# Attention a's output projection and the first FFN in one program

### Which function is being tuned?

```python
x = x + _L0_attn_a_ref(_layernorm(x), Wqkv, Wo)      # ends in: o @ Wo
x = x + _L0_ffn_ref(_layernorm(x), w_fc, w_proj)
...
def bitlinear(x, w):                 # w: sign(round(w / gamma)) * gamma
    xn = layer_norm(x)
    return einsum('bsd,od->bso', absmax_quant(xn), ternarize_weights(w))
h = gelu(bitlinear(x, w_fc))         # 256 -> 1024
return bitlinear(h, w_proj)          # 1024 -> 256
```

### What does the change do?

The two programs become one, `output_and_ffn`, with no barrier between them. The ten steps of the finish keep their order on each engine, and in chosen steps work of FFN tiles 0 to 2 is placed behind the step: on TensorE the turn of `x` tiles 0, 1 and 2 and `fc` of tiles 0 and 1, on ScalarE their copies and all of tile 0 but its hidden copies, on VectorE the clips and the scales. The scales are computed in two parts of four tiles. The finish now has one bank for its turned tile instead of two and one for the projection instead of two (bank 3, then bank 7, which it shares with the turned tile); the other banks hold `fc`'s outputs and a ring of three for turns. `wo_lo` is computed on GpSimd instead of VectorE. The Gelu table is loaded at the start, and the loads for attention b are issued at the start of the joint program. Buffers that both stages need are laid out anew.

```diff
--- before.py
+++ after.py
@@ -887,104 +887,6 @@
...
+def output_and_ffn(nc, ctx, k, name, beside):
 
 
 
     s = Stage(ctx, nc, name)
+    STEPS = NT + 2
+    ring = [("o", 0), ("o", 1), ("o", 2), ("x", 0), ("o", 3), ("o", 4), ("x", 1), ("o", 5), ("o", 6), ("o", 7), ("x", 2),
+            ("h", 0, 0), ("h", 0, 1)]
+    for t in range(3, NT + 2):
+        if t < NT:
+            ring.append(("x", t))
+        ring += [("h", t - 2, 0), ("h", t - 2, 1)]
+    place = {x: n for n, x in enumerate(ring)}
+
+    def o_tok():
+        return k.ps[:, 7, :].rearrange("p (h w) -> p h w", w=2 * HD)
+
+    def y_bank(t):
+        return k.ps[:, 3 if t < 4 else 7, 0:D]
...
 
+            def turn_out(t):
+                if t >= 1:
+                    pe.wait_ge(s("normal"), t)
+                if t == 7:
+                    pe.wait_ge(s("x_new"), 5)
+                for g in range(4):
+                    ins = pe.transpose(k.ps[:, 7, g * P:(g + 1) * P], k.oT[:, t // 4, g, (t % 4) * P:(t % 4 + 1) * P], k.ident[:, :])
+                ins.then_inc(s("out"), 1)
+
+            def project(t):
+                if t == 0:
+                    pe.wait_ge(s("w_hi"), 1)
+                    pe.wait_ge(s("w_lo"), 1)
+                pe.wait_ge(s("hi"), o_turn(t) + 1)
+                pe.wait_ge(s("lo"), o_turn(t) + 1)
+                if t >= 4:
+                    pe.wait_ge(s("normal"), min(t + 3, NT))
+                if t >= 1:
+                    pe.wait_ge(s("x_new"), t)
+                for a in range(KO):
+                    for m, (part, w) in enumerate(((0, k.wo_hi), (1, k.wo_hi), (0, k.wo_lo))):
+                        ins = pe.matmul(y_bank(t), k.o_hl[:, t % 2, part, a, :], w[:, a, :],
+                                        start=(a == 0 and m == 0), stop=(a == KO - 1 and m == 2))
+                ins.then_inc(s("y"), 1)
+
...
+            for i in range(STEPS):
+                if i < NT:
+                    turn_out(i)
+                if 1 <= i < NT + 1:
+                    pe.wait_ge(s("normal"), i)
+                    turn(o_turn(i - 1), k.on[:, (i - 1) % 2, :], KO)
+                if i >= 2:
+                    project(i - 2)
+                if i == 3:
+                    turn_x(0)
+                if i == 5:
+                    fc(0)
+                    turn_x(1)
+                if i == 8:
+                    fc(1)
+                    turn_x(2)
+            turn_hidden(0)
+            for t in range(3, NT + 3):
+                if t < NT + 1:
-                    proj(t - 3)
+                    turn_x(t)
+                if t < NT + 2:
+                    turn_hidden(t - 2)
+                proj(t - 3)
...
+            act.activation(k.wo_hi[:, :, :], k.w_o[:, :, :], ACT.Copy).then_inc(s("w_hi"), 1)
+            act.activation(k.warm[:, :], k.ones[:, 0:1], ACT.Gelu)
+            for i in range(1, NT + 1):
+                hi_out(i - 1)
+                if i == 3:
+                    hi_x(0)
+                if i == 5:
+                    hi_x(1)
+                if i == 6:
+                    gelu(0)
+                if i == 7:
+                    centre(0)
+                if i == 8:
+                    hi_x(2)
+                    square(0)
+            gelu(1)
+            centre(1)
+            hi_hidden(0)
+            square(1)
+            for t in range(3, NT + 4):
                 if t >= 4:
                     act.wait_ge(s("proj"), t - 3)
                     act.activation(k.o_raw[:, t - 4, :], k.ps[:, 7, 0:D], ACT.Copy).then_inc(s("o_raw"), 1)
...
         @block.gpsimd
         def _(pool):
+            pool.wait_ge(s("w_hi"), 1)
+            pool.tensor_tensor(k.wo_lo[:, :, :], k.w_o[:, :, :], k.wo_hi[:, :, :].bitcast(F32), ALU.subtract).then_inc(s("w_lo"), 1)
             for t in range(2, NT + 1):
                 if t < NT:
+                    pool.wait_ge(s("x_stat"), t + 1)
                     pool.tensor_scalar(k.xn[:, t, :], k.x[:, t, :], k.mv[:, t, 0:1], None, ALU.subtract).then_inc(s("x_centred"), 1)
                 if t >= 3:
...
             def x_all(t):
 
                 xc = k.xn[:, t, :]
+                dve.wait_ge(s("x_stat"), t + 1)
                 c.step(dve.tensor_scalar(xc, k.x[:, t, :], k.mv[:, t, 0:1], None, ALU.subtract))
...
+            def scale(tiles):
+                dve.wait_ge(s("x_stat"), tiles.stop)
+                ffn_norm(dve, c, k, tiles).then_inc(s("scale"), 1)
...
+            for i in range(STEPS):
+                if i < NT:
+                    normalise(i)
+                if 1 <= i < NT + 1:
+                    lo(o_turn(i - 1), k.o_hl[:, (i - 1) % 2], KO, 0)
+                if i >= 2:
+                    add(i - 2)
+                if i == 2:
+                    x_all(0)
+                if i == 3:
+                    lo_x(0)
+                    x_all(1)
+                if i == 5:
+                    scale(slice(0, 4))
+                    lo_x(1)
+                if i == 6:
+                    x_max(2)
+                if i == 8:
+                    hidden_clip(0)
+                    lo_x(2)
+                    x_max(3)
+            lo_hidden(0)
+            hidden_clip(1)
+            lo_x(3)
+            x_max(4)
+            hidden_clip(2)
+            scale(slice(4, NT))
+            lo_hidden(1)
+            for t in range(4, NT + 2):
                 if t < NT:
-                    lo(x_turn(t), k.xqT[:, t % 3], KO, 0)
-                if t == 0:
-                    ffn_norm(dve, c, k).then_inc(s("scale"), 1)
-                    x_max(2)
...
+
+        out_a, row_a = sb("out_a", [P, 4, S]), sb("row_a", [P, 2, D])
+        k.oT = out_a[:, :, :].rearrange("p a b -> p (a b)").rearrange("p (u g n) -> p u g n", u=2, g=4)
+        k.w_o = row_a
...
+            k.w_vo = out_a[:, 0:2, :].rearrange("p a b -> p (a b)").rearrange("p (g d) -> p g d", d=D)
...
+            k.c_tok = out_a[:, 3, 0:NT * KVL].rearrange("p (t n) -> p t n", n=KVL)
...
+                    k.wo_hi, k.wo_lo = sb("wo_hi_a", [P, KO, D], F32R, f), sb("wo_lo_a", [P, KO, D], F32R, f)
+                    k.on, k.o_hl = sb("on_a", [P, 2, D], F32, f), sb("o_hl_a", [P, 2, 2, KO, P], F32R, f)
+                    k.rden = sb("rden_a", [P, 2, NH], F32, f)
+                    output_and_ffn(nc, ctx, k, "f1", LoadB(ctx, nc, k, io))
```

More of the change, by code:

```diff
@@ L887, in _ @@
                     out_side(*divmod(i, SIDES))
[L890 to L985, removed]
@@ L994, in ffn_norm, with o_turn @@
     return dve.tensor_scalar(k.sc_fc[:, tiles], k.rstd[:, tiles], k.gamma[:, 0:1], None, ALU.mult)
-def ffn(nc, ctx, k, name, out=None, beside=None):
+def output_and_ffn(nc, ctx, k, name, beside):
     s = Stage(ctx, nc, name)
+    STEPS = NT + 2
[10 more added lines that the diff above has]
+        return k.ps[:, 3 if t < 4 else 7, 0:D]
     def x_turn(t):
-        return t + 2 * max(0, t - 2)
+        return place[("x", t)]
     def hidden_turn(t):
-        return min(t + 3, NT) + 2 * t
+        return place[("h", t, 0)]
+    def o_turn(t):
+        return place[("o", t)]
     def dst(buf, part, w, b0):
@@ L1036, in fc @@
                 pe.wait_ge(s("lo"), x_turn(t) + 1)
-                if t >= 2:
+                if t == 1:
+                    pe.wait_ge(s("x_new"), 4)
+                elif t >= 2:
                     pe.wait_ge(s("gelu"), t - 1)
@@ L1049, in proj @@
                     pe.wait_ge(s("o_raw"), t)
+                else:
+                    pe.wait_ge(s("x_new"), NT)
                 for f in range(FO):
@@ L1054, in proj, with turn_x, turn_hidden @@
                 ins.then_inc(s("proj"), 1)
-            for t in range(NT + 3):
-                if 1 <= t < NT + 1:
+            def turn_x(t):
+                if t < 2:
+                    pe.wait_ge(s("x_clip_dve"), t + 1)
+                else:
+                    pe.wait_ge(s("x_clip"), t - 1)
+                turn(x_turn(t), k.xn[:, t, :], KO)
+            def turn_hidden(t):
+                pe.wait_ge(s("h_clip"), t + 1)
+                for c in range(2):
+                    turn(hidden_turn(t) + c, k.hc[:, t % 2, c * BANK:(c + 1) * BANK], 4)
+            for i in range(STEPS):
[17 more added lines that the diff above has]
+                if t < NT + 1:
                     fc(t - 1)
                 if t < NT:
[L1060 to L1069, removed]
-                    proj(t - 3)
+                    turn_x(t)
+                if t < NT + 2:
+                    turn_hidden(t - 2)
+                proj(t - 3)
         @block.scalar
         def _(act):
-            act.activation(k.warm[:, :], k.ones[:, 0:1], ACT.Gelu)
             def hi(n, buf, w, b0):
@@ L1078, in hi, with hi_x, hi_hidden, hi_out @@
                 act.activation(dst(buf, 0, w, b0), k.ps[:, 4 + n % 3, 0:w * P], ACT.Copy).then_inc(s("hi"), 1)
-            for t in range(NT + 4):
+            def hi_x(t):
+                hi(x_turn(t), k.xqT[:, t % 3], KO, 0)
+            def hi_hidden(t):
+                for n, buf, b0 in chunks(t):
```

(121 more changed lines are left out.)

13 lines of the change are left out of this document (removed).

### What did one profiled run look like?

One profiled execution on the slowest core, in us unless ns is written; L12 is line 12 of the kernel. 1 busy time (PEld: TensorE's weight loads), 2 busy tenths in 40 slices (PEclk: granted clock), 3 DMA queues, 4 the chain that ended last, 5 costly groups with the idle time before them and its releaser, 6 DMA issues. The chain is left out here.

```text
span 734.3 us, 13454 instructions
## 1 busy us (share of the span) xinstructions
PE 655.5 (89%) x5004; PEld 468.3 (64%) x5004; DVE 476.0 (65%) x956; ACT 420.2 (57%) x865; POOL 182.8 (25%) x157
## 2 busy tenths in 40 slices
PE   3999889998759879979999999999999998968895
PEld 1655433332647756657777777777777776767775
DVE  5666878893877765644646565656556566457766
ACT  2557756777168831246556564746565565534684
POOL 4001211112043000036261516143352502224300
PEclk9999979999989999969999999999999999998998
DMA  3000120000093020101010100000000100000001
GB/s 129 1 2 2 47 73 2 2 2 1 1 299 124 1 76 16 29 0 29 2 30 1 29 1 17 16 15 16 17 16 1 29 2 1 1 1 0 1 1 58
DMA packets 11836, 20.06 MB, mean 27 GB/s; under 512 B 2684, under 2 KB 9084, under 8 KB 11644
## 3 DMA queue, kind: packets, MB, share of 16 engines
q1 hardware_dynamic: 11356, 18.34, 8.6%
q10 hardware_dynamic: 416, 0.85, 0.3%
HBM read 13.56 MB, written 1.05 MB: 20 GB/s over the span
## 5 line engine op out<-in xcount | busy, mean ns | idle before, releaser
L226 DVE TENSOR_REDUCE nmax<-banks 128x1 f32<-128x256 f32 (+7 forms) x128 | 96.7, 755 | 104.6 <-PE banks L179 104.6
L177 PE MATMUL banks<-k_hl,q_hl 128*128 128x512 f32 (+3 forms) x576 | 137.6, 366 | 6.5 <-DVE q_hl L1966 5.1
L252 ACT ACTIVATE prob_b<-banks,nmax 128x256 f32<-128x256 f32 (+7 forms) x128 | 94.8, 740 | 76.2 <-DVE nmax L226 74.7
L177 PEld LDWEIGHTS banks<-k_hl,q_hl 128*128 128x128 f32 x576 | 96.9, 192 | 35.1 <-issue 15.8
L758 DVE TENSOR_REDUCE nmp<-banks 128x2 f32<-128x1024 f32 (+3 forms) x96 | 87.8, 953 | 19.8 <-PE banks L647 14.1
L188 PE MATMUL banks<-ident,prob_b 128*128 128x128 f32 x576 | 85.4, 275 | 0.3 <-ACT pT_b L244 0.3
L244 ACT ACTIVATE pT_b<-banks 128x512 f32<-128x512 f32 (+2 forms) x96 | 52.0, 542 | 56.0 <-PE banks L188 54.3
L201 PE MATMUL banks<-pT_b,c_tok 128*64 128x128 f32 x1152 | 77.0, 278 | 0.6 <-DVE oT_b L234 0.5
L854 ACT ACTIVATE pT_a<-banks 128x512 f32<-128x512 f32 (+3 forms) x136 | 58.4, 482 | 29.9 <-PE banks L671 29.1
L201 PEld LDWEIGHTS banks<-pT_b,c_tok 128*64 128x64 f32 x1152 | 61.6, 136 | 11.1 <-issue 10.1
L1933 POOL TENSOR_TENSOR qs<-xn,cos 128x512 f32<-128x512 f32 x28 | 35.8, 1278 | 130.7 <-ACT xn L1912 130.1
(11 more groups left out here) (302 smaller groups left out, 1162.0 us busy)
## 6 DMA issues: line engine op xcount, KB each, us to landing
qs<-xn SPq DMA_DIRECT2D x28, 128.0 KB, 2.3
wT<-in_w_heads_turned SPq DMA_DIRECT2D x1, 3072.0 KB
w_ob<-in_L_attn_b_W_o SPq DMA_DIRECT2D x1, 2048.0 KB
xn<-in_w_fc_turned SPq DMA_DIRECT2D x1, 1024.0 KB, 5.4
tok<-in_w_proj_turned SPq DMA_DIRECT2D x1, 1024.0 KB, 9.0
w_idx<-in_L_attn_b_W_idx SPq DMA_DIRECT2D x1, 1024.0 KB, 5.0
out<-x SPq DMA_DIRECT2D x8, 128.0 KB, 1.8
w_qkv<-in_L_attn_a_Wqkv ACTq DMA_DIRECT2D x1, 768.0 KB, 5.6
```

Source lines behind the costliest of these rows:

```text
L177: ins = pe.matmul(out, q, kk[:, c0:c0 + n], start=(m == 0), stop=(m == len(ps) - 1 and not last))
L226: dve.tensor_reduce(k.nmax[:, qt_of[i], units[u][0] * hu + j:units[u][0] * hu + j + 1], scores_of(i), AX.X, ALU.max, negate=True).then_inc ...
L252: act.activation(probs_of(i, 0, nk), scores_of(i), ACT.Exp, bias=k.nmax[:, qt_of[i], h:h + 1], accum_out=k.den[:, qt_of[i], h:h + 1]).then ...
```

### What were the times without the change?

| | before |
|---|---|
| median of 3 runs | 734.46 us (733.01 to 734.91) |
| profiled execution | 736.03 us, span 734.3 us |
| busy over the span | PE 89%, DVE 65%, ACT 57%, POOL 25% |
| chain that ended last, by line | PE L1236 3%, PE L1278 1%, DVE L1466 1% |
| first operation of the finish (L946, ACT) | 183.17 us |
| last operation of the finish (L975, DVE) | begins at 201.86 us |
| first operation of the FFN's program on ACT (L1074, a table load of 1.28 us) | 202.54 us |
| last eight operations of the FFN (L1180, DVE) | begin at 258.50 us, 3.27 us together |

### What happened to the run time?

New time over old: 1.0105, so slower.

The changed kernel took 744.53 us (739.97 to 747.25, four runs) against 734.68 us (733.01 to 735.94, four runs): a ratio of 1.0105 [1.0063, 1.0148], so slower by about 1%. Run again on another occasion it took 745.21 us (735.27 to 748.07, ten runs) against 736.06 us (732.94 to 743.67, 23 runs), with a ratio of 1.0055 [1.0010, 1.0100].

The account below looks back on a forecast made before the run. The prediction took the finish as bound by VectorE and the FFN by TensorE and ScalarE in turn. A gain of 2.7 us carried to the end gave 734.46 - 2.7 = 731.8 us, range 727.8 to 735.2 us.

Parts of the forecast that it names:

- VectorE is full in the finish: In the finish, VectorE was taken as the bound: busy 3.72 us of 4.00, against TensorE's 3.53 and ScalarE's 0.77.
- the second Gelu begins near 212.3 us: In the FFN, the second Gelu was to begin near 212.3 us instead of 214.54, 2.2 us earlier.
- 207.5 was forecast: In the finish, step 8 was to begin near 207.5 us instead of 199.4, with 6.8 us of added VectorE work before it.
- 2.7 us of that lead are carried to the end: Behind the FFN, 2.7 us were to be saved at the kernel's end, since everything there hangs on the FFN's last tile.
- The second half of the scales takes some back: On VectorE, 2.35 us of scales ahead of hidden tile 1's subtractions were to take back some of TensorE's 4 us lead.
- The slow case: In the finish, single banks cost 0.4 us more a step over eight steps and second scales stall TensorE 2.35 us: 737.8 us at worst.
- the prediction allowed 1.5 us for such waits: On VectorE up to step 8 of the finish, 1.5 us was added for waits on the turns and single banks.

### Why was the prediction wrong?

The prediction said 731.8 us (727.8 to 735.2), slower by over 0.3% with a chance of 0.14. Measured: 744.53 us, against 734.68 us before. The main cause is TensorE's granted clock, of which the prediction said nothing: with the change most executions had a mean clock of 0.949 to 0.956, where nearly all of the kernel before had 0.960 or more, and the span times the clock is the same for both, about 708 us. Most of the time was lost behind the two joined stages, in code that is the same.

- **VectorE is full in the finish, so FFN work between its steps lengthens them; the second Gelu begins near 212.3 us.** Right. VectorE stayed at 3.72 us busy of 4, step 8 began on it at 208.00 us, where 207.5 was forecast, and the Gelu began at 212.03, against 214.54 before. Of this lead of 2.51 us, 0.43 was there before the change did anything, as the finish began that much earlier in this trace.
- **2.7 us of that lead are carried to the end.** Wrong, and this is the first step that failed. The third Gelu still led by 2.52 us, the fourth by 0.49, and the FFN's last eight operations began at 258.55 us against 258.50. TensorE arrived early at the turn of hidden tile 1 and waited 3.66 us there, because the turn needs VectorE's clip, whose reduction began at 216.36 us against 217.19 before, only 0.8 us earlier: VectorE subtracts hidden tile 0 first, and that waits for ScalarE's copies behind its second Gelu. TensorE began the turn 1.66 us earlier than before. Behind the wait the turns took 1.97 us instead of 1.22 and the products 2.87 instead of 2.17, at a mean clock of 0.64 instead of 1.00, so that the products ended only 0.3 us earlier than before (223.15 against 223.47 us). Holding the clock there doesn't save the lead: with that wait filled with unread matmuls the fourth Gelu came 7.31 us behind the third (8.79 with the change, 6.76 before), but the fifth came 6.37 us behind the fourth, where it was 5.14 before. A lead on one engine is worth only as much as the lead of the last one of those it meets.
- **The second half of the scales takes some back.** Not in the trace: it ran from 221.85 to 224.26 us, when TensorE was busy with the delayed products.
- **The slow case was a chain through single banks and a stall behind the second half of the scales, 735.5 to 737.8 us.** The side was right, the mechanism was not. TensorE did wait for VectorE in steps 6 and 7 (2.65 us for a normalised tile, 0.61 for the added x and 1.17 for a low part), and VectorE waited 1.90 us there for the projections, where the prediction allowed 1.5 us for such waits. But the joint program as a whole took only 0.5 us longer from its first operation to the last eight.
- **Nothing was said of the clock.** This is the step that missed the outcome: the sum has no term for it, so it stood at nothing. In fourteen executions of the change the clock was 0.960 to 0.965 in five, with 735.3 to 740.0 us, and 0.949 to 0.956 in nine, with 743.1 to 748.1 us. In the 23 executions of the kernel before that ran beside ten of these it was 0.960 or more in all but one. The span times the clock is the same, 705.8 to 708.9 us with the change and 708.3 us in the median before. Where the clock was as before, the change took what the kernel before takes (735.27 us at 0.965, against 736.06 us in the median).

That the change's time comes back with the clock is shown by adding work in TensorE's waits: with 63 unread matmuls in six of them the changed kernel took 734.49 us, against 745.21 us without them on the same chip, with a median clock of 0.973 instead of 0.951. On another chip, where the kernel before took the same 736.06 us, it took 732.20 us with 25 of them in the four waits of the finish alone, and 737.22 us with 24 in the wait of 3.66 us alone; the change without fillers was not run there. These kernels keep the FFN work between the steps, so that placing doesn't by itself cost the time. With it all behind the steps the joint program took 743.47 us, no better than the change; there the loss was inside the joined stages, at a mean clock of 0.85 over 80 us instead of 0.94. The same sort of fillers brought the kernel before from 736.06 to 731.53 us, level with the filled change. From the first operation of the finish to the last eight of the FFN the two filled kernels took 73.98 us (the kernel before) and 73.96 us (the change, its four waits in the finish filled), where the unfilled ones took 75.33 and 75.81 (one trace of each). So the work of the two versions costs the same.

Most of the lost time lies far behind the change. In the profiled execution of 739.97 us the delay was 0.05 us at the end of the joint program and 4.08 us at 613 us, in code that is the same. There a stretch at half clock (1.2 of 2.4 GHz) that the kernel before has too, at 293 us, lasted 10.2 us instead of 3.4 (from 290 to 305 us the mean clocks make 5.1 us of full-speed time lost instead of 1.7, and at half clock each takes two), and one of about 3.6 us was new between 600 and 620 us, where the mean clock was 0.91 instead of 1.00. In an execution of 744.97 us, the usual level of the change, 7.6 of the 9.2 us by which it was longer than the kernel before, both counted from the first operation of the finish, were lost between the end of the FFN and 317 us, and the half-clock stretch lasted 13.6 us.

The Trainium skill, in "TensorE: Matmul & The Clock Gate", Part 1, says that the clock follows how busy the engine has been lately, and that the number of slow matmuls at a kernel's start differs from run to run with the phase of the clock gate. The traces agree that executions of one kernel differ: two of the change, alike in their instructions, had mean clocks of 0.960 and 0.951, with a half-clock stretch of 10.2 us in one and 13.6 us in the other. That the phase is the reason is shown by no run here.

What stays open: what in the joint program makes the clock fall 90 us later. The fillers end the waits of the finish, but they also shift in time what comes behind them, and no run shifted it without filling a wait, so it isn't shown that the waits themselves are the cause. The half-clock stretch near 293 us follows 32 matmuls of 8 columns in the kernel before and in the change, while the change with the four waits filled has the same matmuls (from 287.64 us) and a clock of 1.00 from 290 to 305 us. The early loads and the new layout were in the filled versions too, which held their clock, so they aren't enough to lower it; they were not undone alone. Which of the four waits in the finish counts most was not tried.

### What carries over to other kernels?

Overlapping two stages gives no more than the engine that is full in one of them leaves free, here VectorE in the finish. TensorE's waits were only moved, from behind the finish into it: it was busy for 59.51 of 80 us before and for 58.82 after. When a kernel is bound by TensorE for long stretches, look at the mean granted clock of every timed execution beside its time, and at span times clock, which was about 708 us for both kernels. Compare positions in two traces from the first operation of the stage in question, not from the start of the span: it lay anywhere from 179.13 to 185.11 us in the traces of these kernels, whose work up to there is the same. Unread matmuls in TensorE's waits are a cheap experiment to tell the clock from the work, and gave 0.5% to the kernel before as it stood, though five of eleven executions stayed at 735.37 to 736.50 us.

### What did the runs show of the hardware?

- The same program ran at two levels: ten executions of the change took 735.27 to 738.03 us at a clock of 0.962 to 0.965, or 744.97 to 748.07 us at 0.949 to 0.951. Four others took 739.97 to 747.25 us at 0.960 to 0.951.
- The granted clock can fall while the profile shows TensorE busy all the time: in the change, 5.00 us busy of 5.00 from 295 to 300 us, at a clock of 0.50. What it did before were 32 matmuls of 8 columns, from 288.86 to 292.49 us, then products of 512 columns. The same matmuls were not followed by a fall in the change with four waits filled (1.00 from 290 to 305 us).
- Added matmuls shortened the kernel: 63 of them in the changed kernel took it from 745.21 to 734.49 us, and 21 of 512 columns in the kernel before from 736.06 to 731.53 us.
